# Six score units of grouped attention placed between the inputs of two samples, and sums of key halves made by POOL

### What does this kernel compute?

```python
q = (x @ wq).reshape(Bq, Tq, N_KV, N_REP, HEAD_DIM)
k_lat = (x @ wk_down).reshape(Bq, Tq, N_KV, D_LAT)
v_lat = (x @ wv_down).reshape(Bq, Tq, N_KV, D_LAT)
k = jnp.einsum('bkhl,ld->bkhd', k_lat, wk_up)
v = jnp.einsum('bkhl,ld->bkhd', v_lat, wv_up)
scores = jnp.einsum('bqhrd,bkhd->bhrqk', q, k) * scale
scores = jnp.where(causal, scores, jnp.finfo(scores.dtype).min)
probs = jax.nn.softmax(scores, axis=-1)
y = jnp.einsum('bhrqk,bkhd->bqhrd', probs, v)
return y.reshape(Bq, Tq, N_HEADS * HEAD_DIM) @ wo
```

### What was edited?

In `weigh`, each of the two key halves had its own multiplication with ones, 256 and 128 columns wide, added in PSUM. Now POOL adds, after each exponential, the second half's 128 columns to the first half's columns of the same queries, into 128 new columns of `pr`. The multiplication with ones reads the first 128 columns and these new ones through a strided access, 256 columns once per head. It waits for a new semaphore, `merged`.

At the start of the stage, the inputs of sample 0 alone come first. Then each of six score units is followed by one part of the inputs of samples 1 and 2. These six units alternate between both pairs of banks, so that a unit waits for the maxima of the unit before the last.

```diff
+    AHEAD = UNITS + 2
...
-        pr = sb("pr", [P, 2, UNITS, 2, ROW])
+        pr = sb("pr", [P, 2, UNITS, 2, ROW + P])
...
+        def score_bank(unit):
+            return 2 if unit < AHEAD and unit % 2 else 0
...
+            for n in range(B):
+                for u in range(UNITS):
+                    at = pr[:, n % 2, u]
+                    reach(pool, expd, UNITS * n + u + 1)
+                    pool.tensor_tensor(at[:, :, ROW:ROW + P], at[:, :, P:L], at[:, :, L:ROW],
+                                       ALU.add).then_inc(merged, 1)
...
-                dve.tensor_reduce(nmx[:, n % 2, 0, heads], X2[:, :, 0:P], AX, ALU.max, negate=True)
-                dve.tensor_reduce(nmx[:, n % 2, 1, heads], X2[:, :, P:ROW], AX, ALU.max, negate=True).then_inc(maxed, 1)
+                b = score_bank(UNITS * n + u)
+                dve.tensor_reduce(nmx[:, n % 2, 0, heads], ps[:, b:b + 2, 0:P], AX, ALU.max, negate=True)
+                dve.tensor_reduce(nmx[:, n % 2, 1, heads], ps[:, b:b + 2, P:ROW], AX, ALU.max,
+                                  negate=True).then_inc(maxed, 1)
...
-                act.activation(pr[:, n % 2, u], Y2, ACT.Exp).then_inc(expd, 1)
+                act.activation(pr[:, n % 2, u, :, 0:ROW], Y2, ACT.Exp).then_inc(expd, 1)
...
+                b = score_bank(unit)
+                X = [ps[:, b + i, :] for i in range(2)]
...
-                    reach(pe, maxed, unit)
+                    reach(pe, maxed, unit - 1 if unit < AHEAD else unit)
...
-                    for r in range(4):
-                        last = pe.matmul(sums[32 * r:32 * r + 32, t * L + mh * P:(t + 1) * L],
-                                         core.col("ones")[:, 0:32], pr[:, n % 2, units[r], r % 2, m_cols],
-                                         start=(mh == 0), stop=(mh == 1), skip_group_check=True)
+                reach(pe, merged, UNITS * n + 2 * t + 2)
+                for r in range(4):
+                    at = pr[:, n % 2, units[r], r % 2, 0:P]
+                    both = bass.AP(at.tensor, at.offset, [list(at.ap[0]), [ROW, 2], [1, P]])
+                    last = pe.matmul(sums[32 * r:32 * r + 32, t * L:(t + 1) * L], core.col("ones")[:, 0:32], both,
+                                     start=True, stop=True, skip_group_check=True)
...
-            for n in range(LEAD):
-                turn_x(n)
-                queries(n)
-                keys_values(n)
+            turn_x(0)
+            queries(0)
+            keys_values(0)
             pe.wait_ge(built, 1)
-            for unit in range(UNITS + 2):
+            for unit in range(AHEAD):
                 attend(unit, -1, 0)
+                n, part = 1 + unit // 3, unit % 3
+                (turn_x, queries, keys_values)[part](n)
             turn_shifts(0)
```

More of the change, by code:

```diff
@@ L1731, in gqa @@
         ps = core.psum
-        X, Y = [ps[:, i, :] for i in range(2)], [ps[:, 2 + i, :] for i in range(2)]
-        X2, Y2 = ps[:, 0:2, 0:ROW], ps[:, 2:4, 0:ROW]
+        Y, Y2 = [ps[:, 2 + i, :] for i in range(2)], ps[:, 2:4, 0:ROW]
         front, yl_bank, sums, y = ps[:, 4, :], ps[:, 5, :], ps[:, 6, :], ps[:, 7, 0:2 * C]
@@ L1738, in gqa @@
             sem(n) for n in ("normed", "xT_ps", "xT_sb", "q_ps", "q_sb", "kv_ps", "kv_sb"))
-        s_ps, maxed, high, stacked, shift_ps, shift_sb, st_ps, expd = (
-            sem(n) for n in ("s_ps", "maxed", "high", "stacked", "shift_ps", "shift_sb", "st_ps", "expd"))
+        s_ps, maxed, high, stacked, shift_ps, shift_sb, st_ps, expd, merged = (
+            sem(n) for n in ("s_ps", "maxed", "high", "stacked", "shift_ps", "shift_sb", "st_ps", "expd", "merged"))
         av_ps, yl_sb, inverted, scaled, y_ps, added = (
@@ L1794, in add @@
                     core.take_stats(dve, n // 2)
-            for i in range(2 + UNITS):
+            for i in range(AHEAD):
                 maxima(i // UNITS, i % UNITS)
```

### Where does the old version spend its time?

One profiled execution on the slowest core, in us unless ns is written; L12 is line 12 of the kernel. 1 busy time (PEld: TensorE's weight loads), 2 busy tenths in 40 slices (PEclk: granted clock), 3 DMA queues, 4 the chain that ended last, 5 costly groups with the idle time before them and its releaser, 6 DMA issues. The chain is left out here.

```text
span 2059.1 us, 43641 instructions
## 1 busy us (share of the span) xinstructions
PE 1709.0 (83%) x17137; PEld 1153.3 (56%) x17137; DVE 1432.1 (70%) x2996; ACT 1075.5 (52%) x1863; POOL 162.8 (8%) x247
## 2 busy tenths in 40 slices
PE   4899996777776888757777699987978999999698
PEld 2444443455554656635555455446745777777576
DVE  7455554799994888769999433557744778788666
ACT  1788887566654233046665200225853555555387
POOL 2000000000002333300000011440000000000000
PEclk9999999899997999979999899998977999999899
DMA  5000000000000000000011200780000000000011
GB/s 208 2 2 2 2 2 1 0 1 1 1 1 1 1 1 1 1 11 31 31 42 31 92 0 0 273 311 1 0 0 2 3 3 2 3 3 3 2 36 46
DMA packets 60228, 59.35 MB, mean 29 GB/s; under 512 B 1937, under 2 KB 59537, under 8 KB 59665
## 3 DMA queue, kind: packets, MB, share of 16 engines
q1 hardware_dynamic: 60048, 56.82, 8.1%
HBM read 48.03 MB, written 8.78 MB: 28 GB/s over the span
## 5 line engine op out<-in xcount | busy, mean ns | idle before, releaser
L634 ACT ACTIVATE spike_w<-banks 128x1024 f32<-128x1024 f32 x256 | 244.7, 1025 | 44.7 <-PE banks L669 43.6
L1846 ACT ACTIVATE gqa_pr<-banks 128x768 f32<-128x768 f32 x128 | 104.3, 815 | 82.3 <-PE banks L1975 82.2
L1005 PE MATMUL banks<-wguT,fp_xqT 128*128 128x352 f32 x256 | 124.1, 573 | 25.9 <-ACT fp_xqT L944 22.0
L683 PE MATMUL banks<-spike_w,spike_vp 128*32 128x256 f32 x2048 | 137.9, 387 | 3.1 <-ACT spike_w L634 1.4
L1766 DVE TENSOR_REDUCE gqa_nmx<-banks 128x2 f32<-128x256 f32 x128 | 54.1, 423 | 112.7 <-PE banks L1964 109.9
L1405 PE MATMUL banks<-taps_w,hyena_xnT 128*128 128x384 f32 x384 | 131.4, 493 | 0.0
L1596 DVE SCALAR_TENSOR_TENSOR ternary_hl<-banks,ternary_hr 128x512 fp32r<-128x512 f32 x128 | 86.1, 691 | 62.4 <-ACT ternary_hr L1635 62.0
L151 DVE BATCH_NORM_STATS2 st<-x 128x6 f32<-128x128 f32 (+1 forms) x512 | 109.9, 283 | 18.5 <-DMA x<-scratch 10.9
L1780 DVE RECIPROCAL gqa_total<-gqa_total 128x128 f32<-128x128 f32 x128 | 120.0, 942 | 1.7 <-ACT gqa_total L1852 1.7
L1006 PE MATMUL banks<-wguT,fp_xqT 128*128 128x352 f32 x256 | 111.1, 520 | 0.0
L1016 PE MATMUL banks<-weights,fp_hq 128*128 128x128 f32 (+1 forms) x384 | 56.9, 287 | 62.0 <-DVE fp_hq L861 46.3
(11 more groups left out here) (263 smaller groups left out, 4304.9 us busy)
## 6 DMA issues: line engine op xcount, KB each, us to landing
hyena_toep<-filters SPq DMA_DIRECT2D x64, 512.0 KB, 7.9
x<-in_x SPq DMA_DIRECT2D x4, 1024.0 KB, 14.6
scratch<-x SPq DMA_DIRECT2D x16, 256.0 KB, 2.1
x<-scratch SPq DMA_DIRECT2D x16, 256.0 KB, 2.7
out<-x SPq DMA_DIRECT2D x16, 256.0 KB, 2.3
raw_weights<-in_wr SPq DMA_DIRECT2D x1, 2400.0 KB, 17.4
weights<-in_wf SPq DMA_DIRECT2D x1, 1351.5 KB, 7.9
raw_weights<-in_wr SPq DMA_DIRECT2D x1, 1187.5 KB, 12.8
```

What stands on the lines that cost most here:

```text
L634: act.activation(w[:, u % RING, 2 * half:2 * half + 2, :, :].rearrange("p g m n -> p (g m n)"), banks_of(u, half).rearrange("p a n -> p (a ...
L683: last = pe.matmul(outs[32 * g:32 * g + 32, :], vp[:, s % 2, mh, UNITS * g + j, :], w[:, u % RING, g, mh, :], start=(j == 0 and mh == 0), ...
L1005: pe.matmul(gate[:, half, :], xT_half, core.wguT[:, 0:FFN], start=True, stop=True)
L1846: act.activation(pr[:, n % 2, u], Y2, ACT.Exp).then_inc(expd, 1)
```

### What were the times without the change?

| what | value |
|---|---|
| median of 3 runs | 2058.83 us |
| the profiled execution's own time | 2060.93 us |
| its span in the profile | 2059.1 us |
| PE busy (TensorE matmul) | 1709.0 us, 83% |
| DVE busy (VectorE) | 1432.1 us, 70% |
| ACT busy (ScalarE) | 1075.5 us, 52% |
| POOL busy (GpSimd) | 162.8 us, 8% |
| first and last exponential of grouped attention start at | 1567.5 us, 1936.5 us |
| POOL busy from 1570 to 1960 us | 0.00 us |

### What was expected?

TensorE was taken as the loop's limit (busy 99.47 of 100 us), but waiting at the stage's start. Start waits, clock and loop summed as 2058.8 - 9.5 - 6 - 13 = about 2030 us, range 2022 to 2041 us.

### Did it help?

New time over old: 0.9913, so faster.

The changed kernel takes 2041.76 us (median of 4 runs, 2040.9 to 2044.69), beside 2059.55 us for the kernel before (4 runs, 2058.77 to 2062.58). The ratio is 0.9913, with a 95% interval of 0.9896 to 0.9931: 17.8 us, or 0.87%, faster. The forecast was 2030 us.

The account below looks back on a forecast made before the run.

Parts of the forecast that it names:

- The waits of the start: Stage start, 30.4 us: interleaving covers TensorE's waits for ScalarE's copies and VectorE's maxima; 20.7 us of matmuls stay, 9.5 us go.
- The clock: Dense new start from 1534 us: TensorE's clock rises to 2.4 GHz within it, giving back about 6 us net.
- The loop: Eight 128-column instructions with ones leave each weighing: 0.22 us times 64 is 14 us, counted as 13 for VectorE's little slack.
- POOL off the path: Loop: POOL's 128x256 additions, about 0.64 us each, 2.6 us of a sample's 11.7, stay off the path.
- strongest rival: Loop: POOL and VectorE collide in SBUF, reciprocals stretch, each weighing waits 0.6 us (38 us); about 2075 us; slower 0.03.

### Why was the prediction right in direction and wrong in time?

The forecast was 2030 us with a range of 2022 to 2041 us; 2041.76 us was measured, beside 2059.55 us before. The measured gain of 17.8 us has two causes. At the stage's start, between the end of sample 0's inputs and the loop, TensorE's waits for ScalarE's copies and VectorE's maxima are covered by its own matmuls: 30.4 us became 21.4 us, and with the start changed alone the kernel took 2051.47 us beside 2060.86. In the loop, 128 columns with ones went out of each weighing (the multiplication of probabilities with values and ones): from the first exponential to the last, 369.0 us became 357.6 us, and with the sums changed alone the kernel took 2050.83 us beside 2060.86.

**The waits of the start: right.** The prediction took 20.7 us of matmuls out of 30.4 us and forecast 9.5 us of gain; 9.0 us came. TensorE is busy 20.1 of 21.4 us there.

**The clock: the step that failed.** The prediction said that the new start is dense, that the clock would therefore rise within it, and that this gives about 6 us. The granted clock stayed at the 1.2 GHz level for all of the start and until 9 us into the loop, where it had risen 10 us into the loop before; that gave 0.6 us at most (with the start changed alone, the exponentials of the loop span 368.4 us in place of 369.0). TensorE was busy for 94% of a stretch of 21 us, without any idle time for 18 us of it, and that brought no rise. The runs show that the kind of matmul counts here. With eight bf16 matmuls on all 128 rows of the array, one behind the other, put at the head of the start, the clock rose right behind them, the start behind them took 11.8 us and the kernel 2032.81 us. With sixteen of them ahead of the stage and in the waits of sample 0's inputs, the clock rose before the start, which took 12.5 us, and the kernel took 2028.12 us. With the same sixteen on 32 rows, TensorE equally busy, it did not rise until the loop, and the kernel took 2042.17 us. The Trainium skill, "TensorE: Matmul & The Clock Gate", section "What's actually happening", says that the clock is low by default and that a monitor of how busy the engine has been releases it. By that rule, with busy time as the profile counts it, the start would have been released; the trace shows 0.50, and the measurement decides.

About half of the start's work is score units, whose matmuls use 32 rows each; the rest, the inputs, uses all 128. That this half is what kept the clock down in the start itself is inferred from the run with 32 rows: no run changed the start's own matmuls. The profile held the warning ahead of the change, as its timeline gives the rows of each matmul, while the busy time says nothing of them.

**The loop: right in kind, a little too large.** The prediction counted 0.22 us for each of 64 weighings, 14 us, less 1 us for a slot of VectorE with little slack. 11.4 us came, of which 10.8 us came with the sums changed alone. Each weighing is shorter by 0.22 us (1.44 to 1.22 us). A sample has four slots, from one exponential to the next, and two of them hold a weighing. One of these two passed on all of the 0.22 us, the other 0.16 us: in every second sample VectorE also takes layer-norm statistics there, has no idle time left, and its maxima release TensorE later. With the statistics moved to another slot that slot was 2.82 us in nearly all samples, in place of 2.88 us on average. The kernel's time didn't change by more than the runs scatter (2043.68 us), since the last samples grew by 1.5 us. Over samples 2 to 28 this slot kept back about 1.5 us, and 0.035 us more in the slot behind it another 0.9 us; for the latter no cause was shown.

In the traces of before and after, start and loop together gave 20.4 us where the terms were 9.5 + 6 + 13 = 28.5 us: the clock's term is 6 us of the difference, the loop's 1.6 (the little that the clock gave is counted there), the start's 0.5. The 2.6 us between 20.4 us and the measured 17.8 us lie outside start and loop; single executions of either kernel differ by 3.8 us from each other.

**POOL off the path: right, for the reason given.** The prediction said that a unit of TensorE's work and the value multiplications lie between an addition and its reader. The additions take 725 ns, forecast 640, and from 1600 to 1900 us the trace has no wait of TensorE for them. The prediction's strongest rival, that POOL and VectorE get in each other's way in SBUF, did occur in part, in a place that costs nothing. Timeline of the changed kernel:

```profile
1783.10 0.72 POOL L1764 TENSOR_TENSOR gqa_pr<-gqa_pr 128x256 f32<-128x256 f32 x1 [2.11 <-ACT gqa_pr L1857]
...
1783.14 0.73 DVE L1784 CAST gqa_stack<-gqa_nmx 128x64 bf16<-128x64 f32 x1
```

VectorE's small cast of the maxima starts 0.04 us behind POOL's addition and ends 0.05 us behind its end. Before it took 0.20 us:

```profile
L1773 DVE CAST gqa_stack<-gqa_nmx 128x64 bf16<-128x64 f32 x32 | 6.2, 195 | 1.1
```

On average it takes 683 ns in the changed kernel; the first one there, at 1551.4 us, runs before POOL's first addition at 1563.4 us and takes 195 ns. The Trainium skill, "SBUF — State Buffer", section "SBUF: two separate sides", says that VectorE and GpSimd lock a shared pair of ports for a whole instruction, and that some VectorE operations, those in a two-port mode among them, then wait. By that rule, if the cast runs in such a mode, it has to wait for the addition's end; the trace agrees, 0.73 beside 0.20 us. It costs nothing here because the maxima that TensorE waits for in this slot are ahead of the cast, and the next slot, that with the second weighing, got its full 0.22 us. The reciprocals, which that rival expected to stretch, stayed at 941 ns (942 before).

### What carries over to other kernels?

Read the waits of a stage's start apart from its loop: work of the next samples that lies ready covers them at the price of its order alone, here 9 us of 30. Don't count a rise of TensorE's clock from a busy row of the profile: look at what kind of matmuls fills the stretch, and if they use few rows, try a short row of full ones at its head (here eight took 3.6 us at the low clock, and the whole kernel got 9 us shorter, as much as the new order of the start gave). Before booking 0.2 us per iteration on the limiting engine, look at the slot in which the second engine does its rare extra work, since it is the fullest iteration, not the average one, that keeps the gain back.

### What did the hardware show that was not expected?

- TensorE was busy for 20.13 of 21.40 us with matmuls of which about half of the time goes to ones on 32 rows, and the granted clock was 0.50 to the end. With eight bf16 matmuls of 128x128 by 512 columns ahead of the same start, the clock was 1.00 from there on. Sixteen such matmuls on 32 rows, in the place where sixteen on 128 rows brought the rise, did not bring it.
- The same start, once the clock was up, kept it at 1.00 for 12.5 us. What did not bring the rise did not bring the fall either.
- In the kernel before, in the changed one and in that with added matmuls on 32 rows, the rise came 8.8 to 10 us into the loop, 0.3 to 1.1 us ahead of the first weighing. So it wasn't the weighings that brought it. The matmuls ahead of it are score units and transposed scores, side by side on different rows, and inputs on all 128. Which of them did it is not shown.
- A VectorE cast of 64 columns grew from 195 to 683 ns as soon as POOL added beside it, while reciprocals and maxima kept their times.
